# First-pass attention scores as pairs of heads in two halves of the array

**Profiler page.** How to read it: one execution, slowest core, us unless ns; L and a number is a source line. 1 busy time by engine, 2 the same in 40 slices (tenths; PEclk the granted TensorE clock), 3 DMA queues, 4 the chain that set the end, 5 groups by cost and what they waited for, 6 DMA issues and landing times.

```text
span 2909.1 us, 43253 instructions
## 1 busy us (share of the span) xinstructions
PE 2638.7 (91%) x15701; PEld 1328.5 (46%) x15701; DVE 1813.2 (62%) x4054; ACT 1115.2 (38%) x1702; POOL 997.4 (34%) x1310
## 2 busy tenths in 40 slices
PE   4567789899599898999999999999999999999998
PEld 4444544333244334544454545454544444444444
DVE  7898825799744687878778786868523324520122
ACT  3344411475200354565665656565672001200000
POOL 1000000255477104666766666666671000000000
PEclk8788899899899898999999999999999999999999
DMA  9899996497899421111112121111206979989797
GB/s 342 338 397 382 368 399 244 173 368 312 318 403 405 194 94 60 63 66 63 66 63 82 60 81 70 59 70 59 92 5 240 387 317 366 364 319 394 298 405 287
DMA packets 77795, 659.78 MB, mean 227 GB/s; under 512 B 9872, under 2 KB 18064, under 8 KB 43456
## 3 DMA queue, kind: packets, MB, share of 16 engines
q1 hardware_dynamic: 55808, 572.54, 49.8%
q10 hardware_dynamic: 12992, 71.31, 6.5%
q0 software_dynamic: 8832, 13.81, 1.6%
HBM read 513.97 MB, written 143.65 MB: 226 GB/s over the span
## 4 chain that ended last, share of the span: by engine, by line
PE 65%; DVE 14%; DMA 12%; issue 3%; POOL 3%; ACT 2%; DVEq 0%; ACTq 0%
PE PS L710 9%; PE PS L711 9%; PE PS L712 9%; PE PS L1019 7%; PE PS L927 6%; PE PS L997 6%; DMA adjT_tiles<-tiles 6%; PE PS L1001 6%; DMA adj_rows<-in_adj_dram 4%; PE PS L1033 3%; POOL adj_rows L664 3%; DVE work L1554 3%; DVE near L1654 2%; PE PS L703 2%; DMA adj_rows<-scaled_x_rows,near 1%
## 5 line engine op out<-in xcount | busy, mean ns | idle before, releaser
L1654 DVE CUSTOM_DVE_ANT_0 near<-PS,tiles 128x512 bf16<-128x512 f32 x683 | 454.4, 686 | 68.5 <-PE PS L927 67.3
L682 POOL TENSOR_TENSOR work<-work 128x256 f32<-128x256 f32 x512 | 372.4, 763 | 325.3 <-ACT work L1267 171.9
L682 POOL TENSOR_TENSOR maskb<-maskb 128x256 f32<-128x256 f32 x504 | 365.6, 761 | 179.4 <-PE PS L1019 161.7
L927 PE MATMUL PS<-R,qst 128*128 128x512 f16 x1024 | 386.9, 386 | 29.5 <-DVE rs_part L1654 25.5
L710 PE MATMUL PS<-tiles,XA 128*128 128x512 f16 x976 | 376.8, 386 | 40.4 <-DMA tiles<-adjT_tiles 30.8
L1267 ACT ACTIVATE maskb<-PS,zero 128x512 f32<-128x512 f32 x512 | 330.7, 688 | 210.2 <-PE PS L1001 210.1
L1267 ACT ACTIVATE work<-PS,zero 128x512 f32<-128x512 f32 x512 | 330.3, 687 | 198.7 <-PE PS L1001 198.1
L997 PE MATMUL PS<-qst,R 128*128 128x256 f16 x2048 | 395.0, 275 | 4.1 <-ACT work L1267 2.8
L1001 PE MATMUL PS<-identb,tiles 128*128 128x256 bf16 x2048 | 393.5, 274 | 0.0
L711 PE MATMUL PS<-tiles,XA 128*128 128x512 f16 x976 | 376.3, 386 | 0.0
L712 PE MATMUL PS<-tiles,XA 128*128 128x512 f16 x976 | 374.9, 384 | 0.0
(11 more groups left out here) (250 smaller groups left out, 3652.6 us busy)
## 6 DMA issues: line engine op xcount, KB each, us to landing
tiles<-adjT_tiles SPq DMA_DIRECT2D x168, 2048.0 KB, 9.7
tiles<-in_adj_dram SPq DMA_DIRECT2D x34, 2048.0 KB, 10.5
adjT_tiles<-tiles ACTq DMA_DIRECT2D x32, 2048.0 KB, 7.6
key_segments<-tiles SPq DMA_DIRECT2D x32, 2048.0 KB, 6.6
adj_rows<-in_adj_dram SPq DMA_DIRECT2D x29, 2048.0 KB, 7.7
R<-adjT_tiles SPq DMA_DIRECT2D x2, 2048.0 KB, 10.6
query_chunks<-work SPq DMA_DIRECT2D x6, 512.0 KB, 2.6
qst<-query_chunks SPq DMA_DIRECT2D x6, 512.0 KB, 3.3
```

The lines of the kernel that those rows point to most:

```text
L682: pool.tensor_tensor(even[:, pr, part], even[:, pr, part], odd[:, pr, part], ALU.add).then_inc(paired, 1)
L927: pe.matmul(ring_slot("score", c, qb, h, t), qst[:, q % 2, h, qb * P:(qb + 1) * P], kst[:, h, t * CH:(t + 1) * CH], start=True, stop=True) ...
L1654: dve.tensor_tensor_reduce(out=junk[n % FIRST_RING], in0=first_bank(n), in1=mask_of(b)[:, t * CH:(t + 1) * CH], scale=1.0, scalar=-3.0e38, ...
```

**Timings so far.**

| what | value |
|---|---|
| time, median of 3 runs | 2914.51 us (2910.91 to 2920.44) |
| profiled execution, its time / its span | 2910.86 us / 2909.1 us |
| whole span: TensorE matmul busy | 2638.7 us (91%) |
| whole span: VectorE busy | 1813.2 us (62%) |
| whole span: ScalarE busy | 1115.2 us (38%) |
| 1500 to 1600 us: TensorE / VectorE / ScalarE / GpSimd busy | 97.98 / 75.45 / 61.21 / 68.70 us |
| 1050 to 1100 us (projection): TensorE / VectorE busy | 45.23 / 45.57 us |
| granted clock, 1200 to 1900 us | 1.00 |

**Task.**

```python
q = (x @ Wq + bq).reshape(n, H, C)
k = (x @ Wk + bk).reshape(n, H, C)
v = (x @ Wv + bv).reshape(n, H, C)
attn = jnp.einsum('nhc,mhc->hnm', q, k) / np.float32(np.sqrt(C))
mask = adj == 0.0
neg = jnp.where(mask[None], -jnp.inf, attn)
m = jnp.max(neg, axis=-1, keepdims=True)
all_inf = jnp.isneginf(m)
e = jnp.where(mask[None], 0.0, jnp.exp(neg - jnp.where(all_inf, 0.0, m)))
denom = jnp.sum(e, axis=-1, keepdims=True)
alpha = e / jnp.where(denom == 0.0, 1.0, denom)
out = jnp.einsum('hnm,mhc->hnc', alpha, v)
```

**Patch.** A first-pass score uses only 64 of the 128 stacked rows: the product of the high parts and one of the two cross products with a low part. The strips are placed anew, so that heads 0 and 1 have these in rows 64 to 127 and heads 2 and 3 in rows 0 to 63. Heads 0 and 2 (then 1 and 3) form a pair of matmuls, one in each half of the array's rows, with one wait for both their banks. The ring stays three banks. The 64 pairs of a chunk go into 28 steps (16 pairs in seven steps: 2, 2, 2, 3, 2, 2, 3), where the 128 units went into 26 steps. The last shift is turned in step 31 (before: 29), and VectorE reduces the units in the new order.

```diff
--- before.py
+++ after.py
@@ -43,9 +43,10 @@
-PACE = 5
 LEAD = 3
-LAST_SHIFT = LEAD + -(-PER_CHUNK // PACE)
+PAIR_SLOTS = NB - LEAD - 1
+LAST_SHIFT = NB - 1
+HEAD_PAIRS = ((0, 2), (1, 3))
@@ -97,7 +98,18 @@
+def unit_of(i):
+
+    pair, t = divmod(i // 2, KT)
+    return HEAD_PAIRS[pair][i % 2], t
+
+
+def strips_of(h):
+
+    return (2, 3, 1 - h) if h < 2 else (0, 1, 5 - h)
@@ -921,11 +933,15 @@
-            def score(c, qb, h, t):
-
-                q = c + 1
-                pe.matmul(ring_slot("score", c, qb, h, t), qst[:, q % 2, h, qb * P:(qb + 1) * P],
-                          kst[:, h, t * CH:(t + 1) * CH], start=True, stop=True).then_inc(ring_ready, 1)
+            def score_pair(c, qb, pair):
+                q, last = c + 1, RING[("score", c, qb, *pair[1])]
+                if last >= FIRST_RING:
+                    pe.wait_ge(ring_free, last - FIRST_RING + 1)
+                for h, t in pair:
+                    n, rows = RING["score", c, qb, h, t], slice(64, 128) if h < 2 else slice(0, 64)
+                    pe.matmul(first_bank(n), qst[rows, q % 2, h, qb * P:(qb + 1) * P],
+                              kst[rows, h, t * CH:(t + 1) * CH], start=True, stop=True,
+                              tile_position=(64 if h < 2 else 0, 0)).then_inc(ring_ready, 1)
@@ -933,14 +949,17 @@
-            def next_score(c, u):
-
-                qb, i = divmod(u, PER_BLOCK)
-                if u == 0 and c >= 1:
+            def next_pair(c, v):
+
+                qb, i = divmod(2 * v, PER_BLOCK)
+                if v == 0 and c >= 1:
                     pe.wait_ge(q_in[(c + 1) % 2], 16 * ((c + 1) // 2))
-                score(c, qb, i // KT, i % KT)
-                if shift_behind(c, qb, i) is not None:
-                    shift_rows(c, shift_behind(c, qb, i))
+                score_pair(c, qb, [unit_of(i), unit_of(i + 1)])
+                if shift_behind(c, qb, i + 1) is not None:
+                    shift_rows(c, shift_behind(c, qb, i + 1))
@@ -1037,14 +1058,12 @@
             for c in range(NCH):
                 for kb in range(NB):
-                    u0 = min(PER_CHUNK, max(0, kb - LEAD) * PACE) if c + 1 < NCH else PER_CHUNK
-                    u1 = min(PER_CHUNK, u0 + PACE) if kb >= LEAD else u0
+                    k = min(max(0, kb - LEAD), PAIR_SLOTS) if c + 1 < NCH else PAIR_SLOTS
+                    v0, v1 = (PER_CHUNK // 2 * i // PAIR_SLOTS for i in (k, min(k + 1 if kb >= LEAD else k, PAIR_SLOTS)))
                     for part in range(4):
-                        for u in range(u0 + part, min(u1, u0 + part + 1)):
-                            next_score(c, u)
+                        for v in range(v0 + part, min(v1, v0 + part + 1)):
+                            next_pair(c, v)
                         masked_scores(c, kb, part)
-                    for u in range(u0 + 4, u1):
-                        next_score(c, u)
...
@@ -1383,14 +1402,17 @@
             def strip(r):
-                return slice(C * (r % 4), C * (r % 4) + C)
-
-            for r in range(4):
-                for w, (d0, d1, low) in enumerate(((1, 3, 2), (1, 2, 3))):
-                    mark(dve.scalar_tensor_tensor(sel[:, w, 0, strip(r)], ident[:, strip(r - d0)], -1.0,
-                                                  ident[:, strip(r - d1)], ALU.mult, ALU.subtract))
-                    mark(dve.tensor_copy(sel[:, w, 1, strip(r)], ident[:, strip(r - low)]))
-            settle()
+                return slice(C * r, C * (r + 1))
+
+            for h in range(HEADS):
+                hh, hl, lh = strips_of(h)
+                for w, (two, low) in enumerate((((hh, lh), hl), ((hh, hl), lh))):
+                    for r in two:
+                        mark(dve.scalar_tensor_tensor(sel[:, w, 0, strip(r)], ident[:, strip(h)], -1.0,
+                                                      sel[:, w, 0, strip(r)], ALU.mult, ALU.add))
+                    mark(dve.tensor_tensor(sel[:, w, 1, strip(low)], ident[:, strip(h)], sel[:, w, 1, strip(low)],
+                                           ALU.add))
+                settle()
```

More of the change, by code:

```diff
@@ L98, in first_units @@
 def first_units(j):
-    return [(qb, h, j - 1) for qb in range(BPC) for h in range(HEADS)] if j >= 1 else []
+    return [(qb, h, j - 1) for qb in range(BPC) for pair in HEAD_PAIRS for h in pair] if j >= 1 else []
+def unit_of(i):
[3 more added lines that the diff above has]
+    return (2, 3, 1 - h) if h < 2 else (0, 1, 5 - h)
 def shift_behind(c, qb, i):
@@ L133, in ring_places @@
                 for i in range(PER_BLOCK):
-                    use("score", c, qb, i // KT, i % KT)
+                    use("score", c, qb, *unit_of(i))
                     if shift_behind(c, qb, i) is not None:
@@ L934, in shift_rows, with first_pair @@
                           ident16[:, :], start=True, stop=True).then_inc(ring_ready, 1)
-            def next_score(c, u):
-                qb, i = divmod(u, PER_BLOCK)
-                if u == 0 and c >= 1:
+            def next_pair(c, v):
+                qb, i = divmod(2 * v, PER_BLOCK)
+                if v == 0 and c >= 1:
                     pe.wait_ge(q_in[(c + 1) % 2], 16 * ((c + 1) // 2))
-                score(c, qb, i // KT, i % KT)
-                if shift_behind(c, qb, i) is not None:
-                    shift_rows(c, shift_behind(c, qb, i))
+                score_pair(c, qb, [unit_of(i), unit_of(i + 1)])
+                if shift_behind(c, qb, i + 1) is not None:
+                    shift_rows(c, shift_behind(c, qb, i + 1))
+            def first_pair(two):
+                score_pair(-1, two[0][0], [two[0][1:], two[1][1:]])
             values(0, 0)
@@ L966, in _ @@
                     stack_head(j, i)
-                    for qb, h, t in units[i * each:(i + 1) * each]:
-                        score(-1, qb, h, t)
+                    for u in range(i * each, (i + 1) * each, 2):
+                        first_pair(units[u:u + 2])
             pe.wait_ge(kq_taken, NCH * 2 * HEADS)
             pe.wait_ge(vx_taken, 2 * NCH)
-            for qb, h, t in first_units(KT):
-                score(-1, qb, h, t)
+            units = first_units(KT)
+            for u in range(0, len(units), 2):
+                first_pair(units[u:u + 2])
+                qb, h, t = units[u + 1]
                 if qb >= 1 and h == HEADS - 1:
@@ L1301, in _ @@
                         copy_out(c - 1)
-                    if c >= 1 and kb == LEAD + 4:
+                    if c >= 1 and kb == LEAD + 5:
                         gate(c - 1)
@@ L1650, in take_score @@
                 b = (c + 1) * BPC + qb
-                if h == 0 and t == 0:
+                if (h, t) == unit_of(0):
                     dve.wait_ge(mask_made, PARTS * (b + 1))
@@ L1659, in find_shift @@
             def find_shift(c, qb):
-                dve.wait_ge(ring_free, RING["score", c, qb, HEADS - 1, KT - 1] + 1)
+                dve.wait_ge(ring_free, RING[("score", c, qb, *unit_of(PER_BLOCK - 1))] + 1)
                 link(dve.tensor_reduce(mx4[:, :], mx_part[:, qb, :, :], X_AX, ALU.max))
@@ L1773, in _ @@
                     for i in range(PER_BLOCK):
-                        take_score(c, qb, i // KT, i % KT)
+                        take_score(c, qb, *unit_of(i))
                         if i % KT == 3 and qb + 1 < BPC:
```

**Forecast.** Took TensorE as nearly always busy in attention, VectorE as bounding projection. A chunk goes from 133 to 139 us, less about 2, plus 1 or 2 for mask rows: 4 to 5 us, 30 us over seven; 2944 us, range 2900 to 2978.

**After the run.** Slower: a run takes 2.6% more time than it did.

| kernel | median | runs | ratio to before, 95% interval |
|---|---|---|---|
| before | 2912.71 us | 2907.63 to 2920.44 (4) | |
| changed | 2987.95 us | 2982.83 to 2993.91 (4) | 1.0256 [1.0231, 1.0281] |

A forecast was written before the change was run, and what follows sets the result against it.

The forecast's parts named there:

- the direction: Whole kernel: slower, chance 0.68, against 0.14 for the same and 0.18 for faster.
- the wait: Attention key steps: TensorE waits for banks, about 0.5 us in a two-pair step, 0.65 us more for a third pair.
- the cost of a pair: Attention, first-pass scores on TensorE: if the halves run side by side, a pair costs 0.22 us in place of 0.44.
- the mask rows: Attention: waits for mask rows may rise by 1 or 2 us a chunk with seven-slot placement.
- the projection stage: Stage ahead of attention: bound by VectorE, should not move by more than 3 us.
- The 2 us that were taken off: Attention: about 2 us subtracted from the new chunk of 139 us, for waits counted generously.
- The strongest way to the other side: Attention: reductions overlap pairs, ring waits vanish; chunk 119 us, 14 us less, kernel near 2816 us; faster had chance 0.18.

**Why the prediction was right and wrong.**

**The main cause.** The forecast was 30 us more, 2944 us; the kernel took 75 us more, 2988 us. It is slower because it puts pairs of scores closer together than VectorE can empty their banks. A pair needs two of the three banks, so it waits until the first score of the pair before it is reduced, some 1.2 to 1.3 us after that pair's start; the changed kernel gives TensorE one masked group to do in between, and then TensorE stands. With the same pairs moved to the first and third group of the step (a third pair behind the fourth), and nothing else changed, the kernel took 2918.3 us in place of 2988.0, and a chunk 139.3 us in place of 149.1. That is 70 of the 75 us. With full-height scores in either set of places, the same move took off 68 us (2993.4 to 2925.1). In the changed kernel as it stands, the excess over the kernel before lies at 60 us in the seven chunks and at 20 us ahead of attention.

**Right: the direction and the wait.** Slower was forecast at 0.68, for this wait. It was put at 0.5 us in a step of two pairs and 0.65 us more for a third, 19.2 us over 28 steps. From the traces of six chunks: the way from a masked group to the pair behind it came 216 times and took 119 us more than at 0.22 us each, or 19.8 us a chunk. The kernel before has about 5 us there, so some 15 us a chunk are new. The forecast added its 19.2, less 2, on top of those that were there.

**Wrong: the cost of a pair.** "If the two halves really run side by side, a pair costs 0.22 us in place of 0.44" is the term of the sum that was mis-sized. They do run side by side (the two start within 0.01 us), but the pair costs 0.32 us up to the next masked group, and where no wait hides it 0.31 in place of 0.22 us ahead of it: 0.41 us in all in the middle of a step, against 0.44 for two full scores. With 64 pairs a chunk, 0.1 us behind each is 6.4 us a chunk, 45 us over seven, more than the 30 us by which the forecast fell short in the chunks (60 us measured, 30 forecast); that fewer of the waits were new than forecast, and the mask rows below, offset a part. Two runs show it from both sides. With half-height scores one at a time, at the pace of before, each entry into and exit from half height cost 0.1 us more, and the kernel took 3037.8 us. With full-height scores in the places of the changed kernel it took 2993.4 us, although nothing ran side by side: a chunk was only 2.6 us longer. The Trainium skill says of this, in TensorEngine Tiling (Array Packing), Key Properties, that changing the tiling mode drains TensorE. The trace agrees: 0.31 and 0.32 us between starts across a change of height, 0.22 us without one. And in TensorE: Matmul & The Clock Gate, Part 3, The mechanism, the Trainium skill says that a weight load overlaps a running matmul only where their row groups differ; ahead of that it also names loads into the background weight buffer as ones that are pulled ahead. The rule of the row groups fits the changed kernel: the full-height load behind a pair stood idle 0.23 us. By itself it does not fit the kernel before: the same load started 0.01 us after a full-height score, on the same rows (1500.92 behind 1500.91), and there the measurement decides. Whether the other buffer makes the difference, no run here shows.

**Wrong: the projection stage.** This stage, ahead of attention, was said to be "bound by VectorE and should not move by more than 3 us". The half-height scores in it cost 16 us in the profiled execution. The 45.23 us of TensorE and 45.57 us of VectorE in the table of the kernel before are from 1050 to 1100 us, where the stage ends; from 1020 to 1080 us TensorE was busy in all 60 us and VectorE in 51.7, so what slows TensorE slows the stage. The granted clock fell to 0.50 between 1040 and 1060 us, where it had been 1.00. With full-height scores in this stage alone, the clock stayed at 1.00, attention started at 1112.7 us in place of 1128.6, and the median fell by 9 us, to 2979.2. Giving each bank its own wait there changed nothing (2990.1 us, clock 0.57). In the eight kernels profiled, the four with half-height scores in this stage show 0.50 to 0.57 in that stretch, the four with full-height ones 1.00.

**Small terms.** The 1 to 2 us a chunk more that were forecast for mask rows did not come: VectorE waited 10.9 us for them over 518 scores, 14.3 over 554 before. The 2 us that were taken off because the waits were counted generously should not have been: 19.8 us came, where 19.2 were counted. Of the 8.6 us by which a chunk grew, the pairs (7.7 us less, at 0.32 in place of 0.44 us each) and the waits (15 us more) give about 7, an estimate from the distances above; the rest was not traced.

**The strongest way to the other side** was that the waits vanish and the kernel ends near 2816 us. Moving the pairs apart took about half of the 19.8 us a chunk away and ended at 2918.3 us. Of the 10.3 us left, 3.5 are the change of height ahead of 36 pairs and 6.8 are waits; without these a chunk of 139.3 us would still take some 133 us (an estimate), not 119, since a pair in the middle of a step saves next to nothing. The places themselves neither gain nor cost much: with full-height scores in them the kernel took 2925.1 us.

What stays open: what about half-height scores lowers the clock in the projection but not in the chunks of attention, where it reads 1.00 in the changed kernel too. TensorE's busy time does not tell the cases apart: in the 40 us from 1000 us it was 39.9 us with half height and own waits (the clock then fell) and 39.3 us with full height in every score (it did not). Not tested: an own wait for each bank in the key steps, and pairs set only beside the 32-column matmuls.

**What to carry to other kernels.**

Before packing two matmuls into the halves of the array, count what stands beside them: each change between half and full height cost 0.1 us here, so a pair of 512 columns between full-height neighbours saved 0.03 us of 0.44. At the start of a step, behind the 32-column matmuls, it cost nothing more ahead of it and saved 0.12 us. And when a producer issues in pairs, its ring holds fewer turns than banks: with three banks, the next pair must come no sooner than one reduction and its latency (1.2 to 1.3 us here) behind the last, so put that much other work between them. Work saved on one engine comes back as waiting where the engine that empties its banks sets the distance.

**What was not expected of the hardware.**

A matmul of 64 rows delayed both neighbours of full height: 0.31 and 0.32 us between starts in place of 0.22. In the kernel before, matmuls 32 columns wide also started 0.31 us behind a full-height score (1503.53 to 1503.84). Behind the weighting of values, whose matmuls are 32 columns wide, the pair started after 0.99 us, exactly as a full-height score did: the change of height adds nothing where the shape changes anyway. The granted clock of a stretch of the projection depended on the height of the scores in it (0.50 to 0.57 against 1.00), and in one kernel, with each bank's own wait there, it read 0.57 over 60 us while TensorE was busy in all of them.
